# Moving the transposes of the next H row behind the r*o transposes in a fused macaron block

## The diff under test

The call of `th` in the middle of the slot and the one at the head of slot 1 are taken out; a call for the row after stands behind `attention_rows`, in slots 0 to 4. The number of instructions is the same.

```diff
                 before = t >= 1
-                if t == 1:
-                    th(3)
                 if now:
                     wait(pe, "a_lo", t + 1)
...
                     if t == 0:
                         t1(1, 1)
                         out1_c(6)
-                    elif nxt2 and t > 1:
-                        th(t + 2)
...
                 if now:
                     attention_rows(t)
+                if t + 3 < T:
+                    th(t + 3)
                 if t == 0:
                     out1_c(7)
                 if before:
```

## The computation

```python
def ffn(x):                       # x: (8, 512, 128); the row index is the time step
    c = in_c
    for xt in x:
        ft = sigmoid(xt @ wf.T + c @ uf.T + bf)
        it = sigmoid(xt @ wi.T + c @ ui.T + bi)
        gt = tanh(xt @ wc.T + c @ uc.T + bc)
        c = ft * c + it * gt
    return tanh(x @ wo.T + c @ uo.T + bo)          # H

def attn(x):
    xn = layernorm(x) * ln_w + ln_b
    prev = shift_by_one_token(xn)
    xk, xv, xr = [xn * tm + prev * (1 - tm) for tm in (tmk, tmv, tmr)]
    k, v, r = xk @ Wk.T, xv @ Wv.T, sigmoid(xr @ Wr.T)
    S = scan(decay * S + k * v)                    # over the 512 tokens of a row
    return x + r * (S @ Wo.T)

x = x + 0.5 * ffn(layernorm(x))
x = x + attn(layernorm(x))
x = x + 0.5 * ffn(layernorm(x))
```

## Baseline

| what | value |
|---|---|
| median of three runs | 176.65 us |
| profiled execution | 176.69 us |
| its span, first to last instruction | 174.9 us |
| TensorE matmul busy | 161.6 us (92%), 869 instructions |
| VectorE busy | 130.7 us (75%), 381 instructions |
| ScalarE busy | 111.3 us (64%), 229 instructions |
| GpSimd busy | 106.4 us (61%), 203 instructions |
| chain of waits that ended last | PE 52%, POOL 14%, DVE 13%, issue 11%, ACT 5%, DMA 2% |
| mean granted TensorE clock | 1.000 |

### One profiled run, no edit

How to read it: one execution, slowest core, us unless ns; L and a number is a source line. 1 busy time by engine, 2 the same in 40 slices (tenths; PEclk the granted TensorE clock), 3 DMA queues, 4 the chain that set the end, 5 groups by cost and what they waited for, 6 DMA issues and landing times.

```text
span 174.9 us, 2916 instructions
## 1 busy us (share of the span) xinstructions
PE 161.6 (92%) x869; PEld 126.7 (72%) x869; DVE 130.7 (75%) x381; ACT 111.3 (64%) x229; POOL 106.4 (61%) x203
## 2 busy tenths in 40 slices
PE   6889899999989899989999999999999999789991
PEld 2377888999966586856878688687776866477781
DVE  2899889877875566688969979879796696815354
ACT  3587898886524737668768586695676743514550
POOL 1876877745720888899978889789796250700000
PEclk9999999999999999999999999999999999999999
DMA  5920000000000000000000000000000000000066
GB/s 177 375 109 2 4 2 2 0 4 0 0 2 4 0 0 0 0 0 2 0 4 0 0 2 2 4 0 0 0 0 4 0 2 0 2 0 0 4 240 240
DMA packets 2896, 5.18 MB, mean 30 GB/s; under 512 B 448, under 2 KB 448, under 8 KB 2880
## 3 DMA queue, kind: packets, MB, share of 16 engines
q1 hardware_dynamic: 2592, 4.72, 7.4%
q10 hardware_dynamic: 288, 0.27, 0.5%
HBM read 2.89 MB, written 2.10 MB: 29 GB/s over the span
## 4 chain that ended last, share of the span: by engine, by line
PE 52%; POOL 14%; DVE 13%; issue 11%; ACT 5%; DMA 2%; DVEq 0%; POOLq 0%; ACTq 0%
PE bank L693 12%; PE bank L695 11%; PE bank L694 11%; PE bank L699 9%; PE bank L871 5%; POOL sc L320 5%; POOL ig L372 5%; DVE s_sb L641 2%; DMA X<-x 2%; DVE bn L445 2%; ACT gate L208 1%; POOL sc L322 1%; POOL mix L352 1%; DVE kv L638 1%; DVE X L661 1%
## 5 line engine op out<-in xcount | busy, mean ns | idle before, releaser
L165 ACT ACTIVATE y_rows<-X,sc 128x128 f32<-128x128 f32 x56 | 23.8, 488 | 14.1 <-POOL sc L322 13.6
L693 PE MATMUL bank<-x_hi,wx_hi 128*128 128x256 f32 (+1 forms) x88 | 31.4, 357 | 1.0 <-DVE x_lo L654 0.7
L694 PE MATMUL bank<-x_hi,wx_lo 128*128 128x256 f32 (+1 forms) x88 | 29.2, 331 | 0.0
L695 PE MATMUL bank<-x_lo,wx_hi 128*128 128x256 f32 (+1 forms) x88 | 29.1, 331 | 0.0
L320 POOL TENSOR_TENSOR sc<-sc,minus_half 128x4 f32<-128x4 f32 (+1 forms) x25 | 26.7, 1067 | 2.1
L693 PE MATMUL bank<-c_hi,wc_hi 128*128 128x256 f32 (+1 forms) x71 | 24.5, 345 | 0.5 <-DVE c_lo L560 0.5
L695 PE MATMUL bank<-c_lo,wc_hi 128*128 128x256 f32 (+1 forms) x71 | 23.1, 325 | 0.0
L694 PE MATMUL bank<-c_hi,wc_lo 128*128 128x256 f32 (+1 forms) x71 | 23.1, 325 | 0.0
L388 POOL TENSOR_SCALAR res<-x,sc 128x128 f32<-128x128 f32 x32 | 20.9, 663 | 0.4 <-POOL sc L329 0.4
L208 ACT ACTIVATE gate<-bank,v_cols 128x256 f32<-128x256 f32 x42 | 16.8, 477 | 6.0 <-PE bank L695 6.0
L693 PEld LDWEIGHTS bank<-x_hi,wx_hi 128*128 128x128 f32 x88 | 16.5, 188 | 4.8 <-DVE x_lo L654 1.7
(11 more groups left out here) (99 smaller groups left out, 359.5 us busy)
## 6 DMA issues: line engine op xcount, KB each, us to landing
X<-x SPq DMA_DIRECT2D x8, 256.0 KB, 5.0
out<-X SPq DMA_DIRECT2D x8, 256.0 KB, 2.0
w_t<-weights SPq DMA_DIRECT2D x2, 256.0 KB, 4.6
w_t<-weights ACTq DMA_DIRECT2D x1, 256.0 KB, 4.0
v_cols<-vectors ACTq DMA_DIRECT2D x1, 5.5 KB, 3.0
```

What stands on the lines that cost most here:

```text
L165: i = sc_e.activation(dst[:, n], src[:, n], ACT.Identity, scale=sc[:, ln, par, scale_at, n:n + 1], bias=sc[:, ln, par, bias_at, n:n + 1])
L693: t_e.matmul(dst, w_hi, r_hi, start=start, stop=False)
L694: t_e.matmul(dst, w_lo, r_hi, start=False, stop=False)
L695: return t_e.matmul(dst, w_hi, r_lo, start=False, stop=stop)
```

## Expected

The loop was taken as bound by TensorE neck and neck with a serial VectorE path that releases the o product. Per slot, TensorE's plus 0.44 minus 0.44 us gave 0, so 176.7 us, no change, range 175.7 to 177.8.

## On the chip

Change in run time: +0.65%.

The change makes the kernel a little slower: 178.2 us median of six runs (178.15 to 178.5), against 176.65 us before (176.37 to 177.75). The ratio is 1.0065, with a 95% interval of 1.0042 to 1.0089; the plain medians give 178.2 / 176.65 = 1.0088. Every run after is slower than every run before. The granted clock is not behind it: a run after at a mean clock of 1.0 took 178.18 us, the profiled one before at 1.000 took 176.69. The span of the profiled execution grows from 174.9 to 176.4 us. TensorE runs the same 869 matmuls and is busy for 162.0 us, before 161.6.

A forecast was written before the change was run, and what follows sets the result against it.

The forecast's parts named there:

- what the old place gave back: Ahead of the o product: without the H transposes TensorE arrives up to 0.44 us earlier, but only waits for the scan.
- The price of the transposes at the new place: Behind the r*o transposes, ahead of the gate products: these and the k, v and r products start 0.44 us later.
- the slack of 0.2 us behind the gates: Slot 4, behind the later gates: ig would end at 117.60 us, c starts at 117.79, about 0.2 us left.
- The other side: Without that slack, later gates push state update and scan by 0.44 us in each of four slots, 1.8 us, for 178.4.
- Slots 0 and 1: Row 3's transposes merely change places with one out product there, worth a few tenths at most either way.

## Review

### Why the prediction of no change missed a small loss

The prediction had 176.7 us, no change, with a range of 175.7 to 177.8. The median came out at 178.2, above that range, and the ratio of 1.0065 (1.0042 to 1.0089) is a small but clear loss. It is within 1%, to which the prediction gave a chance of 0.84, but not for the reason given: the path behind the gates had almost none of the room that it was said to have, and the loss stayed that small because only four slots pay it.

**Right: what the old place gave back.** It said that taking the four transposes of an H row, which TensorE had done in the middle of a loop slot, away from their place ahead of the o product would win nothing, as the o product waits there for VectorE's scan. With the transposes behind the products of all three gates, where nothing is lost, nothing was won either: the kernel took 177.0 us, beside 176.79 for the kernel before in the same round, and slots 2 to 5 were 11.37 us long, as before. The price of the transposes at the new place was nearly right, 0.44 us in the forecast: in slot 4 the first product of the gates (x times their weights) started 0.48 us later, counted from the slot's transposes of y, which start at 111.23 us before and 112.25 after. The first row is the kernel before, the second the kernel after:

```profile
113.34 0.50 PE L693 MATMUL bank<-x_hi,wx_hi 128*128 128x512 f32 x1
...
114.84 0.48 PE L693 MATMUL bank<-x_hi,wx_hi 128*128 128x512 f32 x1
```

**Wrong: the slack of 0.2 us behind the gates.** Behind the gates stand ig, the product of the first two gates on GpSimd; fc, the forget gate times the state on VectorE; and c, their sum. The prediction moved the gates and ig of slot 4 by 0.44 us, found that ig would end at 117.60 us and c, which needs it, would start at 117.79, and concluded that this fits. On the clock of the kernel before (both kernels set to the slot's y transposes) ig did end there, at 117.64 us, and fc did start at the old time, 117.09. The step that failed is the silent assumption that fc, on VectorE, runs beside ig, on GpSimd, because no data goes from one to the other. Both read two operands from SBUF, and fc was held until ig had ended: it took 1.09 us instead of 0.66, and c started 0.43 us later. That this is a hold, and not a slower fc, is seen from its ends: in slots 2 to 4 after the change, and in slots 2 to 5 of a run of the kernel before with ig delayed, fc took 0.97 to 1.09 us, and always ended 0.54 or 0.55 us behind ig.

There was next to no slack already before. In slot 4 ig ended at 115.87 + 1.29 = 117.16 us, and VectorE's work ahead of fc, the row below, at 116.79 + 0.38 = 117.17; fc ended 0.59 us behind ig, where a held fc ends 0.54 behind. So 0.05 us of the 0.48 us by which ig ended later were free, and 0.43 us were lost.

```profile
116.79 0.38 DVE L450 BATCH_NORM_AGGREGATE mv<-bn 128x2 f32<-128x6 f32 x4
```

The main cause of the loss is therefore this: the moved transposes make the first two gates almost half a microsecond later, ig on GpSimd ends 0.48 us later, and fc on VectorE can't get through before that end; c, its split, kv, the scan and the o product all follow fc in one serial chain. Slots 2 to 4 lose 0.43 to 0.44 us each in this way. Slot 1, where ig held fc already before the change and both now come 0.46 us later, loses 0.32. With the transposes between the second and third gate's products, where only the forget gate is late, the kernel took 176.7 us. With everything late as after the change, but fc's gate operand in PSUM, fc took 0.66 us and the kernel 176.77. With TensorE's order as before and only ig delayed, by 0.37 us in slot 4, fc took 0.99 us and the kernel 178.89.

The Trainium skill has this conflict in its page "GPSIMD Engine Reference", section "1. Specifications": GpSimd's SBUF interfaces are shared with VectorE, and contend, among others, with VectorE instructions that have two SBUF inputs. The traces agree: 1.09 us for fc with two SBUF inputs beside ig, 0.66 us with one of them in PSUM.

**The other side was named, with its size but not its cause.** The prediction's strongest way to a loss was that the slack is not there, 0.44 us in each of four slots, 178.4 us, and it came at 178.2. The mechanism it gave, later gates that push the state update and with it the scan, is the one that the runs show; what it lacked is the link from ig to fc that makes a delay of ig count almost in full.

**Slots 0 and 1.** The prediction allowed a few tenths either way in the first two slots, where the transposes of row 3 change places with an out product. The first y transposes, in slot 1, started 0.16 us earlier, of which 0.12 us was there already at the first H transposes (53.52 instead of 53.64 us), ahead of the change.

### What to carry to other kernels

Before calling time behind a moved instruction slack, look at what runs on GpSimd and VectorE side by side in that stretch, not only at who waits for whose data: where both read two SBUF operands, as ig and fc here, the later end of the GpSimd instruction can count like a dependency of the VectorE one. An instruction that grows longer with the same shape, such as 0.66 to 1.09 us here, can be a wait that the profile doesn't list. If such work must be late, delay the operand that isn't part of the conflict (here the third gate could come as late at no cost), or keep one VectorE operand in PSUM.

### What the runs showed of the hardware

The hold works in both directions, and in these rows it falls on the instruction that comes second. In slot 4 of the kernel before, GpSimd's small scaling step of line 318 takes 0.20 us beside VectorE's ro (the product of o and r), which has one operand in PSUM. Started 0.09 us behind c, which has both in SBUF, it takes 0.65 us, and it then ends 0.05 us behind c's end (118.53 against 117.79 + 0.69 = 118.48):

```profile
112.48 0.20 POOL L318 TENSOR_SCALAR sc<-mv 128x4 f32<-128x4 f32 x1
...
117.88 0.65 POOL L318 TENSOR_SCALAR sc<-mv 128x4 f32<-128x4 f32 x1
```

A VectorE instruction that reads a single large tensor from SBUF can be held as well: fc of slot 1 is a multiply of the gate by a column. With ig delayed in the kernel before it took 1.41 us (the row below), to 84.08, 0.29 us behind ig's end at 82.50 + 1.29 = 83.79. With the transposes between the second and third gate's products, so that the forget gate was late and ig early, it took 0.55 us, again to 0.28 us behind ig's end. With the gate in PSUM it took 0.75 us, and ended only 0.02 us behind ig. Not every pair conflicts: the four statistics of X took 0.87 us beside ig in slot 4 of the kernel before, and 0.87 us in slot 7, where GpSimd has no ig. What separates these cases was not tried.

```profile
82.67 1.41 DVE L528 TENSOR_SCALAR fc<-gate,v_cols 128x512 f32<-128x512 f32 x1
```
